# Graph layer in split float32: first block in native float32, less on GpSimd, statistics in groups of eight blocks, half the residuals summed early

### What does this kernel compute?

```python
def _layernorm(x, axis=-1, eps=1e-05):
    m = jnp.mean(x, axis=axis, keepdims=True)
    v = jnp.var(x, axis=axis, keepdims=True)
    return (x - m) / jnp.sqrt(v + eps)

def reference(x, adj, L0_gnn_h):        # x, L0_gnn_h: 8192 x 128; adj: 8192 x 8192, all float32
    h = jnp.maximum(_layernorm(x), 0.0)
    return x + (1.0 - 0.1) * (adj @ h) + 0.1 * L0_gnn_h
```

### What was edited?

- The first two pieces (block 0 against chunks 0 to 7) are no longer split. PE multiplies them as they land, in native float32, by an unsplit h block 0: 8 matmuls instead of 24. Block 0 of h is made by VectorE (subtract the mean, clip, multiply), with GpSimd giving the power.
- GpSimd does only the power; VectorE adds eps and makes the shift.
- h is loaded, scaled and split in units of four blocks; statistics, power and shift go over groups of 1, 3, 4, 4, 4 and then eight blocks. The shift is made one piece after the aggregation, and the scaling begins two pieces after the shift.
- The residuals of the first eight chunks to be finished are loaded and summed in the wide part, every twelfth piece, into a ring of eight; the others are loaded five pieces and summed two pieces before their chunk is finished.
- The slots for raw pieces go from 8 to 6. Pieces 0 and 1 are loaded in four parts as before, pieces 2 to 9 in two parts (before: 2 to 5). Twelve warm-up matmuls instead of nine, and all pieces are issued by SyncE.

```diff
-RAW_SLOTS, SPLIT_SLOTS = 8, 3
-RING = 3
-
-
-PARTS = {0: 4, 1: 4, 2: 2, 3: 2, 4: 2, 5: 2}
+NATIVE = QUADS
+
+RAW_SLOTS, SPLIT_SLOTS = 6, 3
...
+X_RING, H_RING = 6, 4
+GROUPS = [(0, 1), (1, 4), (4, 8), (8, 12), (12, 16)] + [(_b, _b + 8) for _b in range(16, BLOCKS, 8)]
+
+
+
+STATS_AT, AGGREGATE_AT, SHIFT_AT, SCALE_AT, LOW_H_AT, LOAD_X_AT = {}, {}, {}, {}, {}, {}
+for _g, (_a, _b) in enumerate(GROUPS):
+    if _g < 3:
+        continue
+    _single = _b - _a == UNIT
+    _d = 5 if _g == 3 else 2 * _a - 12 if _single else 2 * _a - 19
+    for _k in range(_a, _b):
+        STATS_AT.setdefault(_d + _k - _a, []).append(_k)
+    _end = _d + _b - _a
+    AGGREGATE_AT[_end] = _g
+    SHIFT_AT[_end + 1] = _g
+    for _u in range(_a // UNIT, _b // UNIT):
+        _s = _end + 3 + 2 * (_u - _a // UNIT)
+        SCALE_AT[_s], SCALE_AT[_s + 1] = (_u, 0), (_u, 1)
+        LOW_H_AT[_s + 2] = _u
+        LOAD_X_AT[_d - 1 + 4 * (_u - _a // UNIT)] = _u
 
 
...
+RES_RING = 8
+RES_LOAD_AT, RES_SUM_AT = {}, {}
+for _n, (_, _at) in enumerate(FINISH):
+    RES_LOAD_AT[12 + 12 * _n if _n < RES_RING else _at - 5] = _n
+    RES_SUM_AT[20 + 12 * _n if _n < RES_RING else _at - 2] = _n
+WARM_UP = 12
 
 
...
-        x_sb = sb("x_sb", [P, RING, GROUP_MAX, F])
-        h_full = sb("h_full", [P, RING, GROUP_MAX, F])
-        res_sb = sb("res_sb", [P, 2, 2, SEG])
-        residual = sb("residual", [P, SEG])
+        x_sb = sb("x_sb", [P, X_RING * UNIT, F])
+        h_full = sb("h_full", [P, H_RING * UNIT, F])
+        res_sb = sb("res_sb", [P, 2, SEG])
+        residual = sb("residual", [P, RES_RING, SEG])
         finished = sb("finished", [P, 2, SEG])
         stats = sb("stats", [P, BLOCKS, 6])
         mean_var = sb("mean_var", [P, BLOCKS, 2])
...
+            def load_x(n, a, b):
+                if a >= X_RING * UNIT:
+                    sp.wait_ge(h_full_ready, a // UNIT - X_RING + 1)
+                sp.dma_start(x_sb[:, in_x(a):in_x(a) + b - a, :], x[:, a:b, :]).then_inc(x_landed[n], 16)
+
...
+            def load_piece(q):
+                if q >= RAW_SLOTS + NATIVE:
+                    sp.wait_ge(lo_ready, split_through(q - RAW_SLOTS))
+                elif q >= RAW_SLOTS:
+                    sp.wait_ge(piece_used, q - RAW_SLOTS + 1)
+                for i, cols in parts(q):
+                    source = (adj_wide[q // QUADS, q % QUADS, :, cols] if q < WIDE_PIECES else
+                              adj_tall[(q - WIDE_PIECES) // TALL_PIECES, (q - WIDE_PIECES) % TALL_PIECES, :, cols])
+                    landed = part_landed[part_number(q, i)] if q in PARTS else raw_landed[q % RAW_SLOTS]
+                    sp.dma_start(raw[:, q % RAW_SLOTS, cols], source).then_inc(landed, 16)
 
             def load_residual(n):
-                if n >= 2:
-                    sp.wait_ge(residual_ready, n - 1)
-                sp.dma_start(res_sb[:, n % 2, :, :], res[FINISH[n][0], :, :, :]).then_inc(res_landed[n % 2], 16)
+                if n:
+                    sp.wait_ge(residual_ready, n)
+                sp.dma_start(res_sb[:, :, :], res[FINISH[n][0], :, :, :]).then_inc(res_landed, 16)
...
-                    load_residual(len(FINISH) - 1)
-                if q - 9 in FINISH_AT:
-                    store(FINISH_AT[q - 9])
+            load_x(0, 0, 1)
+            load_piece(0)
+            load_x(1, 1, UNIT)
+            load_piece(1)
+            load_x(2, UNIT, 2 * UNIT)
+            for q in range(NATIVE, PIECES):
+                if q in LOAD_X_AT:
+                    u = LOAD_X_AT[q]
+                    load_x(u + 1, u * UNIT, (u + 1) * UNIT)
+                load_piece(q)
+                if q in RES_LOAD_AT:
+                    load_residual(RES_LOAD_AT[q])
+                if q - RAW_SLOTS - 1 in FINISH_AT:
+                    store(FINISH_AT[q - RAW_SLOTS - 1])
             last = len(FINISH) - 1
             sp.wait_ge(finished_ready, last + 1)
             sp.dma_start(out[FINISH[last][0], :, 0:SEG // 2],
...
-                pool.wait_ge(mean_var_ready, g + 1)
-                nc.gpsimd.tensor_scalar(var_eps[:, a:b], mean_var[:, a:b, 1], EPS, None,
-                                        ALU.add).then_inc(var_eps_ready, 1)
-                nc.gpsimd.tensor_scalar(minus_mean[:, a:b], mean_var[:, a:b, 0], -1.0, None, ALU.mult)
                 pool.wait_ge(var_eps_ready, g + 1)
                 nc.gpsimd.tensor_tensor(rstd[:, a:b], var_eps[:, a:b], exponent[:, 0:b - a],
                                         ALU.pow).then_inc(rstd_ready, 1)
-                pool.wait_ge(rstd_ready, g + 1)
-                nc.gpsimd.tensor_tensor(shift[:, a:b], minus_mean[:, a:b], rstd[:, a:b],
-                                        ALU.mult).then_inc(scale_ready, 1)
 
...
+            def scale_h(blocks):
+                for k in blocks:
+                    last = nc.scalar.activation(h_full[:, in_h(k), :], x_sb[:, in_x(k), :], ACT.Relu,
+                                                bias=shift[:, k:k + 1], scale=rstd[:, k:k + 1])
+                return last
+
+            def high_h(u):
+                act.wait_ge(h_full_ready, u + 1)
+                a, at = u * UNIT, in_h(u * UNIT)
+                nc.scalar.activation(h_hi[:, a:a + UNIT, :], h_full[:, at:at + UNIT, :],
+                                     ACT.Copy).then_inc(h_hi_ready, 1)
+
+            def scale_unit(u, half):
+                a = u * UNIT + 2 * half
+                if half == 0:
+                    g = next(g for g, (first, end) in enumerate(GROUPS) if first <= a < end)
+                    act.wait_ge(scale_ready, g)
+                    if u >= H_RING:
+                        act.wait_ge(h_lo_ready, u - H_RING + 1)
+                last = scale_h(range(a, a + 2))
+                if half == 1:
                     last.then_inc(h_full_ready, 1)
-
...
                     wait_landed(act, q, i)
-                    if i == 0 and q >= SPLIT_SLOTS:
+                    if i == 0 and q >= NATIVE + SPLIT_SLOTS:
                         act.wait_ge(piece_used, q - SPLIT_SLOTS + 1)
...
-                if q == 1:
-                    normalise(2, 0, 2)
-                    high_h(2)
+                if q == 4:
+                    scale_unit(1, 0)
                 if q == 5:
-                    normalise(3, 0, 2)
-                if q == 6:
-                    normalise(3, 2, 2)
-                    high_h(3)
-                for g in range(FIRST_STEADY, len(GROUPS)):
-                    if q == steady(g) + 8:
-                        normalise(g, 0, 2)
-                    if q == steady(g) + 9:
-                        normalise(g, 2, 2)
-                    if q == steady(g) + 10:
-                        high_h(g)
+                    scale_unit(1, 1)
+                if q in SCALE_AT:
+                    scale_unit(*SCALE_AT[q])
 
         @block.vector
...
                     last = nc.vector.bn_aggr(mean_var[:, k, :], stats[:, k, :])
                 last.then_inc(mean_var_ready, 1)
-
-            def low_h(g):
+                dve.wait_ge(mean_var_ready, g + 1)
+                nc.vector.tensor_scalar(var_eps[:, a:b], mean_var[:, a:b, 1], EPS, None,
+                                        ALU.add).then_inc(var_eps_ready, 1)
+
+            def make_shift(g):
                 a, b = GROUPS[g]
-                dve.wait_ge(h_hi_ready, g + 1)
-                nc.vector.tensor_tensor(h_lo[:, a:b, :], h_full[:, g % RING, 0:b - a, :],
-                                        h_hi[:, a:b, :].bitcast(fp32), ALU.subtract).then_inc(h_lo_ready, 1)
+                dve.wait_ge(rstd_ready, g + 1)
+                nc.vector.scalar_tensor_tensor(out=shift[:, a:b], in0=mean_var[:, a:b, 0], scalar=-1.0,
+                                               in1=rstd[:, a:b], op0=ALU.mult,
+                                               op1=ALU.mult).then_inc(scale_ready, 1)
+
+            def low_h(u):
+                a, at = u * UNIT, in_h(u * UNIT)
+                dve.wait_ge(h_hi_ready, u + 1)
+                nc.vector.tensor_tensor(h_lo[:, a:a + UNIT, :], h_full[:, at:at + UNIT, :],
+                                        h_hi[:, a:a + UNIT, :].bitcast(fp32), ALU.subtract).then_inc(h_lo_ready, 1)
...
             def add_residual(n):
-                if n:
-                    dve.wait_ge(finished_ready, n)
-                dve.wait_ge(res_landed[n % 2], 16 * (n // 2 + 1))
-                nc.vector.scalar_tensor_tensor(out=residual[:, :], in0=res_sb[:, n % 2, 1, :], scalar=ALPHA,
-                                               in1=res_sb[:, n % 2, 0, :], op0=ALU.mult,
+                dve.wait_ge(res_landed, 16 * (n + 1))
+                if n >= RES_RING:
+                    dve.wait_ge(finished_ready, n - RES_RING + 1)
+                nc.vector.scalar_tensor_tensor(out=residual[:, n % RES_RING, :], in0=res_sb[:, 1, :], scalar=ALPHA,
+                                               in1=res_sb[:, 0, :], op0=ALU.mult,
```

(141 more changed lines are left out.)

69 lines of the change are left out of this document (13 added, 56 removed).

### What does the profiler show before the change?

The page is one execution under the profiler, slowest core; times in us unless marked ns, Lnnn a source line. Parts: engine busy times, 40 slices in busy tenths (PEclk is TensorE's granted clock), DMA queues, the critical chain, the costliest instruction groups (busy, mean ns, idle before and its releaser), DMA issues.

```text
span 720.6 us, 7957 instructions
## 1 busy us (share of the span) xinstructions
PE 709.3 (98%) x3081; PEld 577.8 (80%) x3081; DVE 624.6 (87%) x449; ACT 518.3 (72%) x345; POOL 129.4 (18%) x78
## 2 busy tenths in 40 slices
PE   6999999999999999999999999999999999999998
PEld 3778888888888888888888888888888888888886
DVE  4888988889888898888998888988988889888885
ACT  4877887777887778777766767767677677676773
POOL 3144323444224443234000000000000000000000
PEclk8999999999999999999999999999999999999999
DMA  9999999999999999999999999999999999999980
GB/s 325 419 419 420 421 421 411 398 381 409 383 400 387 391 379 394 394 377 393 382 422 421 420 421 421 420 421 422 422 422 419 421 422 424 421 421 422 420 363 15
DMA packets 45686, 285.74 MB, mean 397 GB/s; under 512 B 5072, under 2 KB 5712, under 8 KB 13648
## 3 DMA queue, kind: packets, MB, share of 16 engines
q1 hardware_dynamic: 45072, 284.18, 96.9%
q10 hardware_dynamic: 576, 1.05, 0.5%
HBM read 281.02 MB, written 4.19 MB: 396 GB/s over the span
## 4 chain that ended last, share of the span: by engine, by line
PE 65%; POOL 16%; DVE 7%; ACT 5%; issue 5%; DMA 1%; ACTq 0%; POOLq 0%; DVEq 0%
PE acc L401 16%; PE acc L402 16%; PE acc L406 16%; PE acc L390 8%; DVE a_lo L299 6%; POOL rstd L210 6%; PE acc L379 5%; PE acc L385 5%; ACT a_hi L247 4%; POOL var_eps L206 4%; POOL minus_mean L208 4%; POOL shift L213 2%; DMA raw<-wide_dram 1%; DVE mean_var L282 1%; ACT h_full L225 1%
## 5 line engine op out<-in xcount | busy, mean ns | idle before, releaser
L299 DVE TENSOR_TENSOR a_lo<-raw,a_hi 128x2048 fp32r<-128x2048 f32 (+2 forms) x266 | 582.2, 2206 | 83.1 <-ACT a_hi L247 82.0
L247 ACT ACTIVATE a_hi<-raw 128x2048 fp32r<-128x2048 f32 (+2 forms) x262 | 485.9, 1868 | 138.1 <-PE acc L406 100.1
L401 PE MATMUL acc<-a_hi,h_hi 128*128 128x512 f32 x512 | 199.2, 389 | 0.0
L402 PE MATMUL acc<-a_hi,h_lo 128*128 128x512 f32 x512 | 199.2, 389 | 0.0
L379 PE MATMUL acc<-a_hi,h_hi 128*128 128x512 f32 x512 | 139.4, 394 | 5.1 <-ACT h_hi L233 2.5
L390 PE MATMUL acc<-a_lo,h_hi 128*128 128x512 f32 x512 | 139.5, 394 | 1.7 <-DVE a_lo L299 0.6
L385 PE MATMUL acc<-a_hi,h_lo 128*128 128x512 f32 x512 | 138.2, 392 | 0.0
L406 PE MATMUL acc<-a_lo,h_hi 128*128 128x512 f32 x512 | 136.8, 389 | 0.0
L379 PEld LDWEIGHTS acc<-a_hi,h_hi 128*128 128x128 f32 x512 | 96.4, 189 | 27.3 <-ACT h_hi L233 3.0
L390 PEld LDWEIGHTS acc<-a_lo,h_hi 128*128 128x128 f32 x512 | 94.9, 188 | 28.4 <-DVE a_lo L299 9.6
L385 PEld LDWEIGHTS acc<-a_hi,h_lo 128*128 128x128 f32 x512 | 97.2, 190 | 20.6
(11 more groups left out here) (13 smaller groups left out, 36.0 us busy)
## 6 DMA issues: line engine op xcount, KB each, us to landing
raw<-tall_dram SPq DMA_DIRECT2D x128, 1024.0 KB, 10.4
raw<-wide_dram SPq DMA_DIRECT2D x122, 1024.0 KB, 7.9
res_sb<-res_dram SPq DMA_DIRECT2D x16, 512.0 KB, 10.3
raw<-wide_dram SPq DMA_DIRECT2D x8, 512.0 KB, 9.1
x_sb<-x_dram SPq DMA_DIRECT2D x15, 256.0 KB, 8.0
out_dram<-finished SPq DMA_DIRECT2D x15, 256.0 KB, 10.3
raw<-wide_dram ACTq DMA_DIRECT2D x4, 256.0 KB, 5.3
raw<-wide_dram SPq DMA_DIRECT2D x4, 256.0 KB, 6.7
```

Of the source, the lines that this page charges most:

```text
L247: nc.scalar.activation(a_hi[:, q % SPLIT_SLOTS, cols], raw[:, q % RAW_SLOTS, cols], ACT.Copy).then_inc(hi_ready, 1)
L299: nc.vector.tensor_tensor(a_lo[:, q % SPLIT_SLOTS, cols], raw[:, q % RAW_SLOTS, cols], a_hi[:, q % SPLIT_SLOTS, cols].bitcast(fp32), ALU.s ...
L401: nc.tensor.matmul(bank, h_hi[:, k, :], a_hi[:, slot, cols], start=(k == 0), stop=False)
L402: nc.tensor.matmul(bank, h_lo[:, k, :], a_hi[:, slot, cols], start=False, stop=False)
```

### How long did it take before?

| | before |
|---|---|
| time, median of 3 | 722.74 us |
| profiled execution, its time / its span | 722.44 us / 720.6 us |
| TensorE (PE) busy, share of the span | 709.3 us, 98% |
| VectorE (DVE) | 624.6 us, 87% |
| ScalarE (ACT) | 518.3 us, 72% |
| GpSimd (POOL) | 129.4 us, 18% |
| moved by DMA | 285.74 MB, mean 397 GB/s |
| granted TensorE clock, mean | 0.995 |

### Faster or slower?

Change in run time: -0.74%.

The changed kernel takes 717.95 us (median of 4; 717.53 to 718.45) against 723.35 us for the kernel before in the same comparison: ratio 0.9926, 95% interval [0.9909, 0.9943], or 5.4 us less.

The account below looks back on a forecast made before the run. The prediction took TensorE to set the end in both parts. 722.7 us less 3.5 (steady wide part) less 5.5 (start) gave 713.7, stated as 713.5 us; range 710.5 to 718.

Parts of the forecast that it names:

- The steady wide part: Wide part: ScalarE's wait for GpSimd's shift should go, ending half of TensorE's surplus time, 3.5 us saved.
- surplus of 6.6 us: Wide stretch: matmuls take 230 ns against 225 ns in the tall one, about 4.6 ns times some 1,440 matmuls.
- The fear: Wide part: fuller VectorE, and scaling of two blocks and h_hi rounding behind one piece; so only half the surplus counted.
- The start: Start of the kernel: TensorE starts near 6.4 us instead of 7.26, native matmuls end near 13.5 us; 5.5 us saved.
- slow piece 2: At piece 2, whose first four matmuls took 2.08 us where later ones took 1.07: 1.5 us should follow.
- new waits: At the start: 0.3 us subtracted from the gain expected there.
- native matmuls: Block 0 at the start: if one costs three to four split ones, the eight take 5.4 to 7.2 us.
- The rival: Wide part: early residuals and six raw slots make pieces land late, 2 to 3% there, about 726 us; slower: chance 0.06.

### Why was the prediction right in its direction and range, and wrong in one of its two terms?

The prediction was 713.5 us with a range of 710.5 to 718. The measured 717.95 us lies inside by 0.05 us, which is luck, and the direction was right. Of the two terms of its sum one held, a little larger than forecast, and one failed.

**The steady wide part: the mechanism was right, the size too small.** The prediction took it that in the wide part each group of h made TensorE wait about 0.5 us, because ScalarE waited for GpSimd to make the shift, and counted on half of a surplus of 6.6 us, 3.5 us. That wait is the main cause of the measured gain. Between pieces 26 and 128 the kernel before took 282.06 us and the changed one 277.44 us: 4.6 us less, with nothing left to gain, as 102 pieces at the 2.72 us of the tall part are the same 277.4 us. ScalarE's wait for the shift went from 35.6 us (90 to 366 us) to none, and TensorE's for the split pieces from 6.0 us to none. Two single edits of the kernel before show it. Leaving GpSimd only the power in the steady groups, with groups of four and everything else kept, took 717.41 us against 724.21 us (ratio 0.9885 [0.9852, 0.9918]). Keeping all four GpSimd operations and only scaling h one piece later on ScalarE took 717.09 us against 724.21 us (ratio 0.988 [0.9841, 0.992]), with the wait for the shift down from 41.7 us to 0.4 us between 36 and 366 us. Both also took 277.44 us from piece 26 to 128. So it was the lateness of a chain of four small operations, 8.6 us long by the mean durations of its parts (2.2, 2.1, 3.0 and 1.3 us between 60 and 340 us), and neither the number of GpSimd's operations nor the size of the groups.

Why these operations are slow can be read from the kernel before, where the same addition of eps on 128x4 once runs beside VectorE subtractions of half the size:

```profile
23.74 2.33 DVE L299 TENSOR_TENSOR a_lo<-raw,a_hi 128x1024 fp32r<-128x1024 f32 x2
23.91 1.12 POOL L206 TENSOR_SCALAR var_eps<-mean_var 128x4 f32<-128x4 f32 x1 [8.59 <-DVE mean_var L282]
```

Beside these two subtractions, some 1.2 us each, it took 1.12 us. Between 60 and 340 us, beside subtractions of 2.28 us, it took 2.18 us. The operation lasted about as long as one VectorE subtraction next to it. The Trainium skill, "GPSIMD Engine Reference", section "1. Specifications", says that GpSimd's SBUF interfaces are shared with VectorE, with contention against VectorE instructions in a 2-port mode or with two SBUF inputs; the subtractions have two SBUF inputs, and the rows fit. No run changed the subtractions, so this part is read from rows and not tested. The run with later scaling shows that the length of the chain costs nothing when there is time for it.

The fear that VectorE, now fuller, and the scaling next to the rounding on ScalarE would keep half of the stalls did not come true. VectorE stood 8.3 us for the power between 36 and 366 us, at most 1.5 us at once, and from 90 us on TensorE did not wait at all.

**The start: the step that failed.** The prediction gave it 5.5 us: piece 2 at 13.5 instead of 17.77 us, 1.5 us from a slow piece 2, and 0.3 us lost to new waits. In the traces piece 2 started at 16.31 us, and by piece 26 the changed kernel was 0.6 us behind the one before (87.61 against 87.03 us). The native matmuls were priced well: each is two records 0.43 us apart, 0.85 us, or 3.8 split ones of 0.227 us, so eight take 6.8 us. TensorE began them at 5.86 us and could have been through by 12.7 us. What was missed is that the start depends on what DMA has delivered. The native matmuls waited for their pieces (3.4 us before their weight loads), and the first half of piece 2 was on chip only at 15.11 us, when h had been ready since 13.4 us. After that the loads did not get ahead until about 90 us: ScalarE waited 12.9 us in all for pieces of the wide part, where it waited for none before. Between pieces 2 and 26 TensorE lost 6.0 us (4.0 us before).

The 1.5 us for the slow piece 2 rested on one execution. In the trace of the kernel before, the granted clock was 0.50 from 18 to 21 us, after TensorE had waited 2.14 us, and piece 2 took 4.39 us. In the changed kernel it waited 2.09 us, the clock stayed at 1.00 and the piece took 3.58 us. But in the kernel before with only the later scaling, whose start is not changed, the clock was 1.00 there too and the piece took 3.28 us. So the 0.8 us between the two traces is not shown to be the change's doing.

Three things of the change brought bytes later or asked for more of them just there. With one engine issuing all loads 5.2 MB moved in the first 18 us (5.5 MB in the changed kernel with all residuals loaded only shortly before they are needed, which starts alike), where the kernel before moved 5.9 MB (325 GB/s). The first groups of eight blocks ask for x earlier, and the first residual comes at piece 12: the three pieces that landed after 37.54 and up to 47.59 us shared DMA with 1.05 MB of x and residual, at 417 GB/s together. And the residual's single buffer made the issuing engine stand still, as from 67.4 to 72.6 us; with all residuals loaded late it stood still for some 16 us at the end of the wide part, and the kernel took 723.9 us. Of these, moving the early residuals to later, which also freed the queue, gave 1.5 us of time (717.33 to 715.8 us, both with piece 0 issued by ScalarE). Two issuers alone made piece 2 start 2.4 us earlier than in the trace of the changed kernel, 0.8 us earlier than in the one with all residuals late, piece 26 0.9 us earlier, and the median 0.6 us lower (717.33 against 717.95 us, from two comparisons). What the earlier x costs no run shows. The Trainium skill, "DMA: Bandwidth & Descriptors", section "Issuing engines are not separate DMA queues", says that issuing from several engines saves only the issuing time, usually small beside the transfer. Here the four issues of piece 0 took SyncE 1.84 us, and of the earlier start little was left at the end, which agrees with it.

What stays open: with both remedies (two issuers and later residuals) TensorE still lost 5.3 us between pieces 2 and 26. DMA ran at 419 to 420 GB/s between 36 and 60 us in those runs and ScalarE still waited for it, so it is partly DMA; how much is the h work of the early groups, meeting engines that have no lead, no run took apart. The start of piece 2 also differed from one profiled execution to another by 1.6 us (16.31 and 14.72 us in kernels alike up to there), so single microseconds of the start read from one trace are uncertain. The steady part explains 4.6 of the 5.4 us between the medians; the traces, which are 4.1 us apart, do not show where the rest is.

**The rival.** The strongest way to slower was that six slots and early residuals would starve TensorE, at 726 us. Waiting for data was real in the early wide part, where moving the early residuals to later made piece 26 1.8 us earlier (86.68 to 84.84 us, both with piece 0 issued by ScalarE); whether six slots had a part in it is not shown, as a seventh made it only 0.4 us earlier. Later it was absent: from piece 26 to 128 no time was lost at all, and in the tall part 222 matmuls run in 50 us as before.

So the gain of the change is no more than what moving the scaling by one piece gives alone: the rest (native block 0, groups of eight, early residuals, six slots) brought nothing measurable on top, 0.9926 [0.9909, 0.9943] against 0.988 [0.9841, 0.992].

### What carries over to other kernels?

When an engine on a side path waits for the same late result in every round, look first at how many steps lie between producer and consumer: one more step of slack can be worth as much as taking the work away. Before counting an earlier start of the bounding engine as gain, add up the bytes that must have landed by then; if the loads run at their ceiling, the earlier start becomes waiting. A single buffer between an engine that runs ahead and one that runs behind stops the whole queue in which its load stands, so put such loads further apart than the lead of the issuer.

### What did the runs show of the hardware that was not expected?

- A small GpSimd operation lasted about as long as one VectorE subtraction beside it: adding eps on 128x4 took 1.12 us beside subtractions of 128x1024 and 2.18 us beside those of 128x2048 (2.28 us).
- GpSimd's power on 128x4 took 3042 ns on average between 60 and 340 us in the kernel before, 2987 ns where it was GpSimd's only operation for a group, and 1195 ns in the kernel with four operations and later scaling: 2.5 times less for the same work, at another moment beside VectorE.
- In the changed kernel with all residuals loaded late TensorE waited 4.71 us, the granted clock was 0.50 from 364 to 368 us, the lower of its two levels (1.2 against 2.4 GHz), and four matmuls took 2.07 us instead of 1.07 us. About 2 us of waiting ahead of piece 2 came out both ways: 0.50 from 18 to 21 us after 2.14 us in the kernel before, 1.00 after 2.09 us in the changed kernel.
